# Writing a graph layer's instruction streams out in full, with five local reorderings

**Trace summary.** One profiled execution on the slowest core, in us unless ns is written; L12 is line 12 of the kernel. 1 busy time (PEld: TensorE's weight loads), 2 busy tenths in 40 slices (PEclk: granted clock), 3 DMA queues, 4 the chain that ended last, 5 costly groups with the idle time before them and its releaser, 6 DMA issues. The chain is left out here.

```text
span 2057.3 us, 43353 instructions
## 1 busy us (share of the span) xinstructions
PE 1715.6 (83%) x9470; PEld 1274.4 (62%) x9471; DVE 1697.8 (83%) x3225; ACT 1228.7 (60%) x4682; POOL 1058.1 (51%) x1137
## 2 busy tenths in 40 slices
PE   4988588878888788888888878888887699999998
PEld 2544366556565566666656556666665488888887
DVE  3685699989989999999999999999997466666664
ACT  2665177767767777676776767777778233333332
POOL 2764766656656566565665656666661122222221
PEclk9999699999999999998999999999998799999999
DMA  5322887777767777787777767777783001100010
GB/s 170 104 84 109 237 242 220 232 209 215 227 199 228 213 219 227 210 234 204 232 234 209 228 206 227 224 212 219 225 240 113 21 31 31 31 31 31 31 31 26
DMA packets 208761, 340.08 MB, mean 165 GB/s; under 512 B 31239, under 2 KB 145173, under 8 KB 208613
## 3 DMA queue, kind: packets, MB, share of 16 engines
q0 software_dynamic: 70960, 235.73, 38.8%
q1 hardware_dynamic: 136117, 101.76, 16.9%
q10 hardware_dynamic: 1536, 1.21, 0.2%
HBM read 317.56 MB, written 21.02 MB: 165 GB/s over the span
## 5 line engine op out<-in xcount | busy, mean ns | idle before, releaser
L642 POOL DMA_INDIRECT sb_r_ring<-kv_table,sb_index x880 | 852.3, 969 | 501.6 <-issue 258.1
L688 ACT ACTIVATE sb_r_ring<-sb_r_ring,sb_r_tmp 128x33 f32<-128x33 f32 x3520 | 787.5, 310 | 0.3
L965 PE MATMUL ps<-sb_r_ring,sb_r_tmp 128*128 128x264 f32 x1760 | 519.4, 421 | 21.8 <-ACT sb_r_ring L688 15.1
L929 PE MATMUL ps<-sb_r_q,sb_r_tmp 128*128 x2640 | 355.5, 287 | 49.7 <-issue 21.2
L688 ACT ACTIVATE sb_r_tmp<-ps 1x256 f32<-1x256 f32 (+1 forms) x385 | 175.8, 457 | 368.7 <-PE ps L941 206.3
L965 PEld LDWEIGHTS ps<-sb_r_ring,sb_r_tmp 128*128 128x128 f32 x1760 | 315.5, 200 | 68.4 <-issue 18.6
L929 PEld LDWEIGHTS ps<-sb_r_q,sb_r_tmp 128*128 128x128 bf16 x2640 | 256.7, 102 | 145.4 <-issue 97.2
L1317 DVE TENSOR_TENSOR sb_r_ring<-sb_r_ring,ps 128x1024 f32<-128x1024 f32 x220 | 266.1, 1209 | 25.3 <-issue 16.2
L1307 DVE TENSOR_TENSOR sb_r_ring<-sb_r_ring,ps 128x1024 f32<-128x1024 f32 x220 | 266.0, 1209 | 15.6 <-DMA sb_r_ring<-kv_table,sb_index 15.6
L842 ACT ACTIVATE sb_r_ring<-ps,sb_cols 128x256 f32<-128x256 f32 x200 | 94.8, 474 | 308.1 <-PE ps L1074 308.1
L1325 DVE TENSOR_REDUCE sb_r_tmp<-sb_r_ring 128x32 f32<-128x1024 f32 x220 | 264.9, 1204 | 0.0
(11 more groups left out here) (146 smaller groups left out, 1828.4 us busy)
## 6 DMA issues: line engine op xcount, KB each, us to landing
sb_r_tmp<-rel_table SPq DMA_DIRECT2D x220, 128.0 KB
sb_r_tmp<-in_ef SPq DMA_DIRECT2D x440, 64.0 KB
sb_r_ring<-kv_table,sb_index POOLq DMA_INDIRECT x880
kv_table<-sb_r_ring SPq DMA_DIRECT2D x50, 260.0 KB, 2.1
sb_r_tmp<-flag_table SPq DMA_DIRECT2D x55, 128.0 KB
sb_r_ring<-in_x SPq DMA_DIRECT2D x5, 1280.0 KB, 16.2
sb_r_ring<-in_x SPq DMA_DIRECT2D x25, 256.0 KB, 2.7
out<-sb_r_ring SPq DMA_DIRECT2D x25, 256.0 KB, 2.2
```

What stands on the lines that cost most here:

```text
L642: pool.indirect_dma_start(out=ring[:, c % RING, a, :], out_offset=None, in_=kv_table, in_offset=bass.IndirectOffsetOnAxis(ap=index[:, c // ...
L688: return nc.scalar.activation(out, in_, ACT.Copy, **kw)
L929: last = mm(queries_ps(c)[:, a, :], hotT[:, c % RING, a, :], part_of(blocks[c % 2 * GROUP_ITEMS + a // HALVES], part), start=(part == 0), ...
L965: last = mm(bank(6 + i, ROW), hot32[:, c % 2, a, :], ring[:, c % RING, a, D:KV], start=(half == 0), stop=(half == HALVES - 1))
```

**Starting point.**

| stretch of the profile, us from the start | TensorE busy, us | VectorE busy, us | ScalarE busy, us | granted TensorE clock |
|---|---|---|---|---|
| 0 to 30: loads, first statistics | 0.83 | 8.82 | 2.58 | 1.00 |
| 30 to 60: first pairs | 27.66 | 16.89 | 14.40 | 0.94 |
| 60 to 320: prepare, gate, first edges | 208.60 | 191.98 | 142.63 | 0.93 |
| 350 to 1500: edges | 948.50 | 1097.35 | 837.32 | 0.95 |
| 1560 to 2057: drain and finish | 457.87 | 294.27 | 165.86 | 0.96 |

**Task.**

```python
xn = _layernorm(x, ln1_g, ln1_b)
q = (xn @ Wq + bq).reshape(n, H, DH)              # H = 8, DH = 32; k and v alike
ep = ef @ We + be                                 # 64 -> 32 for each edge
scores = einsum('ehd,ehd->eh', q[dst], k[src] + ep[:, None, :]) * scale * ew[:, None]
attn = segment_softmax(scores, dst)               # max, exp and sum over the edges of a node
out = segment_sum(attn[:, :, None] * v[src], dst).reshape(n, D) @ Wo + bo
x1 = x + alpha * out
ff = gelu(_layernorm(x1, ln2_g, ln2_b) @ W1 + b1) @ W2 + b2
return _layernorm(x + x1 + beta * ff)
```

**Change tried.**

- Every hardware loop (`Fori`) becomes a Python loop, so that each pass is written out with constants for the loop counter.
- SyncE starts the other four chunks of x only when the first one and the parameters that ScalarE loads have landed. The two loads of `We` count on a semaphore of their own, which TensorE awaits ahead of the first edge projection.
- The query's second part (ScalarE) and third part (GpSimd) are made one tile behind the first.
- In three of four groups ScalarE weighs slot 0 before it copies the one-hots out of PSUM.
- VectorE makes the first two groups' one-hots behind the gate, SyncE starts their loads while the last k and v rows are still being stored, and it awaits the other tables at the gate.

```diff
         def walk(eng, group, first=0):
-            for c in range(first, BODY):
-                group(0, c)
-            with eng.Fori(1, STEPS // ROUND - 1) as it:
+            for it in range(STEPS // ROUND):
                 for c in range(BODY):
-                    group(it, c)
-            for c in range(BODY + ADD_LAG):
+                    if number(it, c) >= first:
+                        group(it, c)
+            for c in range(BODY, BODY + ADD_LAG):
                 group(STEPS // ROUND - 1, c)
...
                 sp.dma_start(x_all[:, cut[i]:cut[i + 1], :], xv[:, cut[i]:cut[i + 1], :]).then_inc(s_x[i], 16)
+                if i == 0:
+                    sp.wait_ge(s_x[0], 16)
+                    sp.wait_ge(s_load, 16 * LOADS)
             sp.wait_ge(s_const, CONSTS)
             for half in range(HALVES):
-                load(we[half * ED:(half + 1) * ED, half, :], A["We"])
+                sp.dma_start(we[half * ED:(half + 1) * ED, half, :], A["We"]).then_inc(s_we, 16)
...
+                if p == PAIRS - 2:
+                    sp.wait_ge(s_tidx, 2)
+                    sp.wait_ge(s_item, 2)
+                    sp.wait_ge(s_tables_out, 16)
+                    for c in range(2):
+                        name_tiles(0, c)
+                        load_rel(0, c)
+                        load_features(0, c)
...
-            with act.Fori(0, PAIRS - 1) as it:
+            def next_tile(it, u, first=False):
+                normalise(2 * it + 2 + u, u, it + 1)
+                part1(2 * it + u, u)
+                place_xT(2 * it + 2 + u, u)
+                if not first:
+                    part2(2 * it + u - 1, 1 - u)
...
-                place_onehots(it, c - HOT_LAG)
-                weigh_slot(it, c - WEIGH_LAG, 0)
-                if g == 1 and chain:
-                    keep_run(it, c - GROUPS)
-                if g == 2 and chain:
-                    place_fade(it, c - GROUPS)
-                weigh_slot(it, c - WEIGH_LAG, 2)
+                if g == 1:
+                    if chain:
+                        exponentials(it, c - GROUPS)
+                    weigh_slot(it, c - WEIGH_LAG, 0)
+                    if chain:
+                        keep_run(it, c - GROUPS)
+                    place_onehots(it, c - HOT_LAG)
+                    weigh_slot(it, c - WEIGH_LAG, 2)
...
-                with pe.Fori(first, end) as it:
+                for it in range(first, end):
...
-            with pe.Fori(0, PAIRS - 2) as p:
+            for p in range(0, PAIRS - 2):
                 pair(p)
...
                 next_index(0, s * GROUPS)
+            gate(dve, 0)
             for c in range(2):
                 onehots(0, c)
-            gate(dve, 0)
             add_edges(0, 0)
```

More of the change, by code:

```diff
@@ L23 @@
 CONSTS = 14
-LOADS = 10
+LOADS = 8
 WEIGHED_BY_SCALAR = 2
@@ L231, in graph_layer @@
         s_load = sem("params_loaded")
+        s_we = sem("edge_weights_loaded")
         s_last = sem("last_dst_loaded")
@@ L453, in _ @@
             sp.sem_inc(s_credit, 1)
-            def load(dst, src):
-                sp.dma_start(dst, src).then_inc(s_load, 16)
             sp.dma_start(last_i[:, :], A["dst_last"]).then_inc(s_last, 16)
@@ L473, in store_kv @@
                                  kv[:, u, :]).then_inc(s_kv_out[u], 16)
[L475 to L486, removed]
             tiles = {}
@@ L519, in load_features, with name_tiles @@
                         .then_inc(s_ef[c % ROUND], 16)
-            def group(it, c):
-                if not live(it, c):
-                    return
+            def name_tiles(it, c):
                 if c % 2 == 0:
@@ L527, in group @@
                         tiles[i] = first[i]
+            def group(it, c):
+                if not live(it, c):
+                    return
+                name_tiles(it, c)
                 load_rel(it, c)
@@ L533, in group @@
                     load_flag_sums(it, c)
[L535 to L539, removed]
+            for it in range(0, TURN + 4):
+                store_kv(it)
+            sp.wait_ge(s_tables, 2)
+            sp.dma_start(rel_table.rearrange("(m p) n -> p m n", p=P), rel_out[:, :, :]).then_inc(s_tables_out, 16)
+            for p in range(TURN + 4, PAIRS):
+                store_kv(p)
+                if p == PAIRS - 2:
[6 more added lines that the diff above has]
+                        load_features(0, c)
+                for m in range(2 * (p - TURN - 4), min(2 * (p - TURN - 3), CCH)):
+                    sp.dma_start(flag_table[m * P:(m + 1) * P, :], flags_out[:, m, :]).then_inc(s_tables_out, 16)
+                if p == PAIRS - 2:
+                    sp.wait_ge(s_sum_rows, 2)
+                    sp.dma_start(sum_table.rearrange("w (m p) -> m w p", p=P), sum_rows[0:CCH, :, :])\
+                        .then_inc(s_tables_out, 16)
             for u in range(2):
                 sp.wait_ge(s_kv_out[u], 16 * PAIRS)
+            sp.wait_ge(s_tables_out, 16 * (CCH + 2))
             gate(sp, 0)
+            load_flags(0, 0)
             walk(sp, group, 2)
@@ L556, in _ @@
             sp.dma_start(x_in[:, :, :], xt[:, 2:4, :]).then_inc(f_x, 16)
-            with sp.Fori(0, PAIRS - 2) as it:
+            for it in range(0, PAIRS - 2):
                 hold(sp, (f_both, it + 2))
@@ L601, in root, with remainder1, remainder2 @@
                     .then_inc(s_rstd, 1)
-            def remainders(n, u):
-                hold(pool, (s_q1, n + 1))
+            def remainder1(n, u):
+                hold(pool, (s_q1, n + 1), (s_q3, n - 1))
                 pool.tensor_tensor(qrest[:, u, :], q32[:, u, :], part_of(n, 0), ALU.subtract)\
                     .then_inc(s_rest1, 1)
+            def remainder2(n, u):
                 hold(pool, (s_q2, n + 1))
@@ L609, in remainders, with pair_and_root @@
                     .then_inc(s_q3, 1)
-            with pool.Fori(0, AHEAD) as p:
+            for p in range(0, AHEAD):
                 root(p)
-            def pair_and_root(p):
-                remainders(2 * p, 0)
+            def pair_and_root(p, first=False):
+                remainder1(2 * p, 0)
+                if not first:
+                    remainder2(2 * p - 1, 1)
                 root(p + AHEAD)
-                remainders(2 * p + 1, 1)
-            pair_and_root(0)
+                remainder1(2 * p + 1, 1)
+                remainder2(2 * p, 0)
+            pair_and_root(0, True)
             for m in range(CCH):
@@ L624, in _ @@
                 tile_rows(1, g_w, "w_rows", m)
-            with pool.Fori(1 + 2 * CCH, MAIN) as p:
+            for p in range(1 + 2 * CCH, MAIN):
                 pair_and_root(p)
-            with pool.Fori(MAIN, PAIRS) as p:
-                for u in range(2):
-                    remainders(2 * p + u, u)
+            for p in range(MAIN, PAIRS):
+                remainder1(2 * p, 0)
+                remainder2(2 * p - 1, 1)
+                remainder1(2 * p + 1, 1)
+                remainder2(2 * p, 0)
+            remainder2(NTILES - 1, 1)
             gate(pool, 0)
@@ L675, in _ @@
                 residuals(p, p)
-            with pool.Fori(0, (PAIRS - 3) // 2) as two:
+            for two in range(0, (PAIRS - 3) // 2):
                 roots_of_pair(2 * two + 1, 1)
@@ L737, in _ @@
             place_xT(1, 1, True)
-            with act.Fori(0, PAIRS - 1) as it:
-                for u in range(2):
[L740 to L746, removed]
+            def next_tile(it, u, first=False):
+                normalise(2 * it + 2 + u, u, it + 1)
+                part1(2 * it + u, u)
+                place_xT(2 * it + 2 + u, u)
+                if not first:
+                    part2(2 * it + u - 1, 1 - u)
+            next_tile(0, 0, True)
+            next_tile(0, 1)
+            for it in range(1, PAIRS - 1):
+                for u in range(2):
+                    next_tile(it, u)
+            part2(NTILES - 3, 1)
+            part1(NTILES - 2, 0)
+            part2(NTILES - 2, 0)
+            part1(NTILES - 1, 1)
+            part2(NTILES - 1, 1)
             gate(act, 0)
@@ L821, in group @@
                     weigh_slot(it, c - WEIGH_LAG, 2)
-                    return
-                if g == 1 and chain:
-                    exponentials(it, c - GROUPS)
-                place_onehots(it, c - HOT_LAG)
-                weigh_slot(it, c - WEIGH_LAG, 0)
-                if g == 1 and chain:
-                    keep_run(it, c - GROUPS)
-                if g == 2 and chain:
-                    place_fade(it, c - GROUPS)
-                weigh_slot(it, c - WEIGH_LAG, 2)
+                if g == 1:
[6 more added lines that the diff above has]
+                    weigh_slot(it, c - WEIGH_LAG, 2)
+                if g == 2:
+                    weigh_slot(it, c - WEIGH_LAG, 0)
+                    place_onehots(it, c - HOT_LAG)
+                    if chain:
+                        place_fade(it, c - GROUPS)
+                    weigh_slot(it, c - WEIGH_LAG, 2)
+                if g == 3:
```

(9 more changed lines are left out.)

**Predicted.** The prediction took VectorE to bound the edge stage (busy 1097 of 1150 us) and TensorE the finish. Its terms, 28 + 7 + 12 + 5 + 2 = 54 us off, gave 2006 us, range 1986 to 2032.

**After the run.** Change in run time: -3.7%.

The kernel after takes 1983.39 us (median of 4 runs, 1981.17 to 1985.01), against 2060.69 us for the kernel before on the same chip (4 runs). The ratio is 0.9633, with a 95% interval of 0.962 to 0.9647. The profiled execution of after took 1982.23 us, its span is 1980.4 us, and it counts 38,735 instructions.

A forecast was written before the change was run, and what follows sets the result against it.

The forecast's parts named there:

- Nine long waits, 28 us, are the price of the edge loops: Edge stage: VectorE's nine long waits, about one per loop pass, go with straight code; 28 us off.
- 7 us at the start, because VectorE's statistics hold the first bias: Start: `We` arrives perhaps 13 us sooner, but the first bias also needs five pairs' statistics; 7 us off.
- 12 us from the later second part: Prepare stage: a second part one tile later ends ScalarE's 24.4 us wait for GpSimd; half taken, 12 us off.
- 5 us at the gate: Gate: GpSimd's 9.3 us wait for VectorE shrinks through earlier loads and later one-hots; 5 us off.
- 2 us in the finish: Finish: bound by TensorE, busy 458 of 497 us, so only 2 us off.
- One-hots behind the weighing: nothing: Edge stage, ScalarE's order: copying one-hots after the weighing was taken as worth nothing.
- Straight code is not fetched fast enough: Rival, all stages: fetching straight code stalls engines as at a jump; about 2110 us, chance of slower 0.04.

**Why the prediction was right in direction and too small.**

The main cause of the measured outcome is that VectorE, which sets the pace of the edge stage, no longer jumps back eight times. With the edge loops alone written out the kernel took 2018.46 us against 2057.73, 39 of the 77 us. With the whole change made and only VectorE's edge loop kept, it took 2015.5 us, 32 us more than with that loop written out too. Most of what lies beside the edge stage, 28 us, was won in the prepare stage and its start: there the early start alone gave 13.8 us and the later query parts alone 12.5 us. Against the forecast of 54 us in all, the edge stage gave 18 us more, the prepare stage with its start 9 us more, and the gate and the finish 4 us less.

The trace of the kernel that keeps VectorE's loop alone points to a fetch of instructions as the price of a jump. VectorE stands idle for 2.9 to 3.5 us at each of the eight jumps, with its queries ready 6.9 to 7.5 us before the product that waits, and in each of these gaps an instruction packet moves. The page "Runtime: NRT & Kernel Launch" of the Trainium skill (section "Instruction fetch mechanics") says that instructions are prefetched in sequence only, and that a taken branch whose target is not in the window has to fetch it first. The traces agree, with the packet in every gap and no such gap at the ninth branch, which is not taken. How far the window reaches no run here shows.

- *Nine long waits, 28 us, are the price of the edge loops.* This is the step that failed: the mechanism was right, the size was off, 28 us where the nine passes gave 43. Only the longest waits were counted, and one of the nine, 2.8 us for a late fade, was no jump: nine passes have eight. The nine passes got 43.1 us shorter between the two traces, and the time 39 us shorter with the edge loops alone written out. Steps with a jump lasted 27.9 to 28.6 us instead of 24.2 to 25.0, 30.7 us in the eight; the steps behind them were up to 1.2 us longer, 4.7 us in all, the step with the late fade was 3.3 us longer, and each plain step was about 0.13 us longer in the loop. The mean length of a step with a jump less that of a plain step would have come nearer: 28.2 - 23.7 = 4.5 us, times eight, and 0.13 us for some thirty others, 40 us. That would be near in part by luck, as the written-out steps in the place of a jump still last 24.2 to 25.0 us and not 23.7.
- *7 us at the start, because VectorE's statistics hold the first bias.* This term was too small as well. The first bias (VectorE's addition that ends a query projection) did come 7.9 us earlier, but the gain is 15 us by the fourth tile, and with the early start alone it was 13.8 us by the last one. TensorE's first projections are slow (four wide matmuls take 3.62 us, later 1.88), and it now does them, and the placement of the items, beside the statistics; before, the second tile waited for all that. Looking at the first tile alone hid it.
- *12 us from the later second part.* The parts made one tile behind, with all loops kept, took 12.5 us out of the prepare stage and 12.1 us off the time (2045.59 against 2057.73), and ScalarE's wait for GpSimd's remainder fell from 24.4 us to 1.3. This term held; that its size fits so well is in part luck, as one half of that wait was a choice that no number gave. The prepare loops written out alone took 6.9 us out of the stage, but with the early start (13.8 us alone) and the parts (12.5) the three do not add: the kernel after has 27.8 us, so in it little or nothing is left for the loops.
- *5 us at the gate.* It is 3.4 us up to the first addition, read from the two traces, as the gate's edits were not run alone: GpSimd's wait fell from 9.3 to 5.4 us, and the first gathered rows took 0.8 us longer from their issue to their use.
- *2 us in the finish.* Nothing: 449.8 us from its first denominator to the end before, 450.1 after. TensorE's longest wait there in all, for VectorE, is 13.5 us with loops and 13.8 without; why its jumps cost no time there was not tried.
- *One-hots behind the weighing: nothing.* With the old order put back into the kernel after it took 1987.46 us against 1983.39, with overlapping intervals; its trace has two steps that are 3.7 us longer and waits of 8.3 us for the fade that the other has not. Whether the term is nothing stays open.
- *Straight code is not fetched fast enough.* This rival did not come about: the written-out kernel has nearly 80 per cent more instruction traffic (2.47 MB against 1.38), plain steps of about 23.73 us throughout, and a finish of the same length.

The parts do not add up to the whole: run alone, the edge loops, the prepare loops, the later query parts and the early start gave 39.3 + 10.8 + 12.1 - 1.3 = 60.9 us, against 77.3. The early start accounts for 11 of the 16 us. Alone it won 13.8 us ahead of the edge stage and ended at 2059.0 us, no faster than before, because the edge loops' passes took 11.4 us longer, mostly in waits behind the jumps. With the loops written out the passes take 1074.9 us, and the start's gain lasts to the end. That the early start is worth its 14 us within the whole change is read from the traces; the change without it wasn't run.

**What to carry to other kernels.**

When an engine with no slack runs a hardware loop, compare the length of a whole step across the jump with the same step in straight code, and the steps behind it too, rather than adding up the waits that the profile lists. A wait that recurs at the first instruction behind the jump once in each pass can belong to the jump even where the profile names another engine as the releaser: look whether that engine was done in time, as it was at all eight jumps here, by 6.9 us or more. A stage won ahead of such a loop can be lost in it, so test an early gain with the loop gone before it is called worthless.

**What the runs showed of the hardware.**

- A jump of a loop whose body is 20 groups long costs VectorE 2.9 to 3.5 us of idle time at the jump (in the kernel before, and with VectorE's loop alone kept), and about 4 us in the length of the step: 28.2 us on the mean before, 24.4 after.
- The price of a jump is not a constant: 27.9 to 28.6 us for the step in the kernel before, 28.6 to 30.6 us once a few instructions ahead of the loops and the start of the stage had changed. The idle time at the jumps grew only from 25.2 to 26.2 us in all, so it is mostly the waits behind them that grew. Which of the two changes did it stays open.
- Written out, every fifth step still lasts 24.2 to 25.0 us, with a gap of 0.4 us before the first sum of items. The code reads the names of the items once more at the start of each copy of the round, as the loop needed; taking that out wasn't tried.
